# Reordering the last batch of a fused attention and feed-forward kernel

**Profiler page.** How to read it: one execution, slowest core, us unless ns; L and a number is a source line. 1 busy time by engine, 2 the same in 40 slices (tenths; PEclk the granted TensorE clock), 3 DMA queues, 4 the chain that set the end, 5 groups by cost and what they waited for, 6 DMA issues and landing times.

```text
span 443.7 us, 6876 instructions
## 1 busy us (share of the span) xinstructions
PE 390.8 (88%) x2309; PEld 242.0 (55%) x2309; DVE 377.1 (85%) x822; ACT 229.0 (52%) x367; POOL 111.5 (25%) x162
## 2 busy tenths in 40 slices
PE   2897357786999999999999999999999999989796
PEld 0543242442675568554955486538654775558355
DVE  3989999899987998889888988898889967996764
ACT  1688634653627652676247732765285527650540
POOL 1031813043040413133131413060506030412200
PEclk9899579898999999999999999999999999999999
DMA  7992020000010000100010001000100010000101
GB/s 277 371 301 95 0 95 2 1 0 0 1 35 15 0 1 1 47 0 0 0 47 0 0 0 47 0 0 0 47 0 0 0 44 7 0 1 0 49 0 48
DMA packets 13537, 17.02 MB, mean 38 GB/s; under 512 B 440, under 2 KB 12240, under 8 KB 13264
## 3 DMA queue, kind: packets, MB, share of 16 engines
q1 hardware_dynamic: 13520, 16.80, 11.1%
HBM read 12.59 MB, written 4.21 MB: 38 GB/s over the span
## 4 chain that ended last, share of the span: by engine, by line
PE 64%; DVE 24%; ACT 5%; issue 5%; DMA 1%; SPq 0%; DVEq 0%; ACTq 0%
PE ring L1075 18%; PE ring L1122 16%; PE rows L1145 11%; PE ring L1131 6%; PE ring L1105 6%; PE turn L1044 3%; DVE wraw L754 3%; PE rows L1085 2%; DVE hidden_all L761 2%; ACT hidden_all L497 2%; DVE gsum L828 1%; DMA recur<-in_L_attn_w_in_dram 1%; DVE stats L640 1%; DVE recur L712 1%; PE turn L1095 1%
## 5 line engine op out<-in xcount | busy, mean ns | idle before, releaser
L1122 PE MATMUL ring<-ffn_in,wguT 128*128 128x512 f16 x512 | 117.5, 382 | 14.9 <-DVE wraw L754 10.7
L1122 PEld LDWEIGHTS ring<-ffn_in,wguT 128*128 128x128 bf16 x512 | 48.9, 99 | 78.3 <-ACT wraw L491 12.7
L1075 PE MATMUL ring<-h_hi,win_hi 128*128 128x512 f16 x160 | 61.1, 382 | 1.0 <-DVE h_lo L671 0.9
L1075 PE MATMUL ring<-h_lo,win_hi 128*128 128x512 f16 x160 | 60.9, 381 | 0.0
L1075 PE MATMUL ring<-h_hi,win_lo 128*128 128x512 f16 x160 | 60.9, 381 | 0.0
L1145 PE MATMUL rows<-wprojT,hidden_all 128*128 128x256 bf16 x512 | 60.1, 273 | 0.7 <-DVE hidden_all L761 0.6
L491 ACT ACTIVATE wraw<-ring,now_f 128x512 f32<-128x512 f32 x64 | 43.9, 686 | 28.2 <-PE ring L1122 28.2
L754 DVE SCALAR_TENSOR_TENSOR wraw<-ring,now_f,wraw 128x512 f32<-128x512 f32 x64 | 47.5, 742 | 9.6 <-PE ring L1122 8.4
L1145 PEld LDWEIGHTS rows<-wprojT,hidden_all 128*128 128x128 f16 x512 | 49.3, 98 | 9.0 <-DVE hidden_all L761 3.5
L497 ACT ACTIVATE hidden_all<-wraw 128x512 f16<-128x512 f32 x64 | 40.0, 625 | 13.0 <-DVE wraw L754 13.0
L761 DVE TENSOR_TENSOR hidden_all<-wraw,hidden_all 128x512 f16<-128x512 f32 x64 | 44.8, 700 | 0.9
(11 more groups left out here) (172 smaller groups left out, 657.6 us busy)
## 6 DMA issues: line engine op xcount, KB each, us to landing
x_all<-in_L_attn_x_dram SPq DMA_DIRECT2D x8, 512.0 KB, 9.7
out_dram<-x_all SPq DMA_DIRECT2D x7, 512.0 KB, 2.9
wraw<-in_L_ffn_w_gate_up_dram SPq DMA_DIRECT2D x1, 2048.0 KB, 14.0
gates<-gate_rows_dram SPq DMA_DIRECT2D x2, 1024.0 KB, 5.7
ffn_in<-in_L_wmod_dram SPq DMA_DIRECT2D x3, 512.0 KB, 8.5
recur<-in_L_attn_w_in_dram SPq DMA_DIRECT2D x1, 1280.0 KB, 6.2
wraw<-in_L_ffn_w_proj_dram SPq DMA_DIRECT2D x1, 1024.0 KB, 15.8
out_dram<-x_all SPq DMA_DIRECT2D x2, 256.0 KB, 2.2
```

The source lines that it names most:

```text
L1075: mm = pe.matmul(ring[n % 4][:, :], w, r[:, h, :], start=(k == 0), stop=(k == 5))
L1122: mm = pe.matmul(ring[2 * ((m + 1) % 2) + which][:, :], wguT[:, h, at:at + P], r[:, h, :], start=(k == 0), stop=(k == 3))
```

**Starting point.**

| | before |
|---|---|
| median of 3 runs | 447.7 us (446.62 to 448.32) |
| the profiled execution's own time | 446.64 us |
| its span | 443.7 us |
| TensorE matmul (PE) busy | 390.8 us (88%) |
| VectorE (DVE) busy | 377.1 us (85%) |
| ScalarE (ACT) busy | 229.0 us (52%) |
| GpSimd (POOL) busy | 111.5 us (25%) |
| chain that ended last | PE 64%, DVE 24%, ACT 5%, issue 5% |
| the two stores of the last batch | 256 KB each, 2.2 us from issue to landing (median) |

**Task.**

```python
h = _layernorm(x) * (1 + ca) + sa
x = x + ga * attention(h, w_in, w_out)
h = _layernorm(x) * (1 + cb) + sb          # the second layer norm
# the feed-forward ("second") layer
gu = h @ ternary(w_gate_up).T              # 256 -> 2 x 1024
gate, up = split(gu)
hid = silu(gate) * up
hn = hid * rsqrt(mean(hid * hid) + eps)    # over the 1024 hidden features
x = x + gb * (hn @ ternary(w_proj).T)      # 1024 -> 256
```

**Patch.** On TensorE, in the last batch, four of the eight transposes of the second layer norm's result now stand behind the sums of squares of batch 6, then come eight matmuls of batch 6's third down tile, then the other four transposes, then the rest of that down projection. VectorE normalises a half and then adds up the diagonals of two tiles, twice. In the tail, each of the four token tiles has a PSUM bank of its own for the down projection (`last_bank`); blocks 0 to 5 of tiles 0 and 1 are summed ahead of the sums of squares, and the rest follows them. VectorE waits for and scales each tile by itself; tiles 2 and 3 are added and stored singly.

```diff
+        last_bank = rows[0:2] + ring[2:4]
+        LAST_TILES = ((0, 2), (2, 1), (3, 1))
...
-            for n in range(2):
+            for n, (first, count) in enumerate(LAST_TILES):
+                at = slice(first, first + count)
                 sp.wait_ge(last_out, n + 1)
-                sp.dma_start(x_rows[B - 1][:, 2 * n:2 * n + 2], x_all[:, B - 1, 2 * n:2 * n + 2]).then_inc(stored, 16)
-            sp.wait_ge(stored, 16 * (B + 1))
+                sp.dma_start(x_rows[B - 1][:, at], x_all[:, B - 1, at]).then_inc(stored, 16)
+            sp.wait_ge(stored, 16 * (B - 1 + len(LAST_TILES)))
...
-            hidden_squares(f - 1)
             for n in range(2):
-                normalise(1, f, xn2, range(2 * n, 2 * n + 2), after=n, signal=True)
+                tiles = range(2 * n, 2 * n + 2)
+                normalise(1, f, xn2, tiles, after=n, signal=True)
+                hidden_squares(f - 1, tiles)
...
             hidden_squares(f)
-            for n in range(2):
-                scale_ffn(f, range(2 * n, 2 * n + 2))
-                dve.wait_ge(f_scaled, f * NT + 2 * n + 2)
-                xs = x_all[:, f, 2 * n:2 * n + 2]
-                dve.tensor_tensor(xs, xs, ffn_g[:, 2 * n:2 * n + 2], ALU.add).then_inc(last_out, 1)
+            dve.wait_ge(hrs_ok, f + 1)
+            for first, count in LAST_TILES:
+                for t in range(first, first + count):
+                    dve.wait_ge(down_ps, f * NT + t + 1)
+                    scale_tile(f, t, last_bank[t][:, 0:D])
+                dve.wait_ge(f_scaled, f * NT + first + count)
+                xs = x_all[:, f, first:first + count]
+                dve.tensor_tensor(xs, xs, ffn_g[:, first:first + count], ALU.add).then_inc(last_out, 1)
...
+            def down_part(f, t, m, dst):
+                for part in range(2):
+                    mm = pe.matmul(dst, hid_hl[:, m, t, part], wprojT[:, m, :],
+                                   start=(m == 0 and part == 0), stop=(m == NH - 1 and part == 1))
+                if m == NH - 1:
+                    mm.then_inc(down_ps, 1)
...
-            down(B - 2, (2, 3))
             for n in range(2):
                 pe.wait_ge(ln_xn[1], B + n)
                 turn_tokens(xn2, t2_ps, range(2 * n, 2 * n + 2))
+                if n == 0:
+                    down(B - 2, (2,), range(NH // 2))
+            down(B - 2, (2,), range(NH // 2, NH))
+            down(B - 2, (3,))
             for m in range(NH):
                 if m == 1:
                     pe.wait_ge(hms_ok, B - 1)
                 gate_up(B - 1, m)
-            down(B - 1, (0,))
+            f = B - 1
+            pe.wait_ge(lo_ok, f * NH + NH - 2)
+            for t in range(2):
+                for m in range(NH - 2):
+                    down_part(f, t, m, last_bank[t][:, 0:D])
+            pe.wait_ge(lo_ok, f * NH + NH)
             square_sums(0)
             square_sums(1)
-            down(B - 1, (1, 2, 3))
+            for t in range(NT):
+                for m in range(NH - 2 if t < 2 else 0, NH):
+                    down_part(f, t, m, last_bank[t][:, 0:D])
```

More of the change, by code:

```diff
@@ L762, in low, with hidden_squares @@
                                   hid_hl[:, m, :, 0], ALU.subtract).then_inc(lo_ok, 1)
-            def hidden_squares(f):
-                for t in range(NT):
+            def hidden_squares(f, tiles=range(NT)):
+                for t in tiles:
                     if t % 2 == 0:
@@ L774, in hidden_squares, with scale_tile, scale_ffn @@
                         accum_out=hid_ms[:, t:t + 1])
-                ins.then_inc(hms_ok, 1)
-            def scale_ffn(f, tiles=range(NT)):
+                if tiles[-1] == NT - 1:
+                    ins.then_inc(hms_ok, 1)
+            def scale_tile(f, t, src):
+                g = gate_of(f, 1).rearrange("p b d -> p (b d)")
+                dve.scalar_tensor_tensor(ffn_g[:, t], src, hid_rs[:, t:t + 1], g, ALU.mult,
+                                         ALU.mult).then_inc(f_scaled, 1)
+            def scale_ffn(f):
                 dve.wait_ge(hrs_ok, f + 1)
-                for t in tiles:
+                for t in range(NT):
                     if t % 2 == 0:
                         dve.wait_ge(down_ps, f * NT + t + 2)
-                    g = gate_of(f, 1).rearrange("p b d -> p (b d)")
-                    dve.scalar_tensor_tensor(ffn_g[:, t], rows[t // 2][:, (t % 2) * D:(t % 2 + 1) * D],
-                                             hid_rs[:, t:t + 1], g, ALU.mult, ALU.mult).then_inc(f_scaled, 1)
+                    scale_tile(f, t, rows[t // 2][:, (t % 2) * D:(t % 2 + 1) * D])
             def first_ln(b):
@@ L1134, in square_sums, with down @@
                 mm.then_inc(gram_ps, 1)
-            def down(f, tiles):
+            def down_part(f, t, m, dst):
[4 more added lines that the diff above has]
+                    mm.then_inc(down_ps, 1)
+            def down(f, tiles, parts=range(NH)):
                 for t in tiles:
-                    n = t // 2
-                    k = 0
-                    for m in range(NH):
+                    for m in parts:
                         if t == 0 and m in (0, NH - 2, NH - 1):
@@ L1143, in down @@
                             pe.wait_ge(lo_ok, f * NH + done)
[L1144 to L1149, removed]
+                        down_part(f, t, m, rows[t // 2][:, (t % 2) * D:(t % 2 + 1) * D])
             def turn_weights(n0, n1):
```

**Estimate beforehand.** TensorE was taken to bound the kernel at both changed places, in the last batch after the loop. Gains of 2.3 us and 1.4 us, 3.7 us together, gave a forecast of 444.0 us, range 442.4 to 445.9.

**After the run.** The edit saved 1.3% of the run time.

| | before | after |
|---|---|---|
| median | 447.4 us (445.85 to 448.32, 6 runs) | 441.19 us (438.92 to 443.58, 6 runs) |
| ratio | | 0.9867, 95% interval 0.9831 to 0.9903 |
| the profiled execution's own time | 446.64 us | 443.58 us |
| its span | 443.7 us | 441.1 us |
| start of the last output projection | 399.80 us | 401.67 us |

The kernel became faster, by more than was forecast. Times in the tables are read from the traces; a span is printed to 0.1 us, so what is counted to its end is no finer than that. The profiled execution of the changed kernel is the slowest of its six: it came 1.87 us later to the last output projection, in code that the change does not touch. So the two traces are compared from that matmul on, which starts the last batch's own stretch. There the changed kernel gained 43.90 - 39.43 = 4.47 us.

What follows compares the result with a forecast made beforehand.

Steps and rivals of the forecast that it cites:

- the tail: Last batch, from the last sums of squares to the end: 1.3 us shorter, plus perhaps 0.1 from a smaller last store.
- the first place: Last batch, layer norm and transposes ahead of the last expand part: the last wait ends 2.3 us earlier than 411.56.
- ScalarE's copy of the scales: Before the last expand part: moves from 408.27 to near 409.2 and is then the last wait.
- The last 24 down matmuls: TensorE, before the last expand part: 2.6 us, ending at about 411.5 just as that part can start, so no cost.
- I count 1.3 us in all: Tail: 40 instead of 48 matmuls, one scaling and one half-size add after the last matmul, less some given back by VectorE.
- A smaller last store may give 0.1: End of the tail: the smaller last store may save 0.1 us.
- VectorE's work on the third tile: Tail: VectorE, busy with tile three, gives some of the gain back, leaving 1.3 us in all.
- The sum is 2.3 + 1.4 = 3.7 us: Whole last batch: 2.3 us from layer norm and transposes plus 1.4 us from the tail, 3.7 us in total.

**Why the prediction was right in direction and too small in size.**

- **Direction and mechanism.** It said that the transposes of the second layer norm and the tail of the last batch lie on the path that sets the end, and that both get shorter. They do: from the start of the last output projection to the end the changed kernel took 39.43 us instead of 43.90, a gain of 4.47 us, and that is the main cause of the measured outcome. With the layer norm and transposes (the first place) changed alone that stretch was 2.41 us shorter, with the tail changed alone 2.02 us.
- **First place.** Forecast 2.3 us, with ScalarE's copy of the scales as the last wait, ready 9.4 us after that output projection began. Measured: VectorE's modulation waited for that copy, and began after 9.39 us; the expand part came 2.50 us earlier. The gain hangs on VectorE's order: with the squares put first again and all else as changed, TensorE stood idle for 1.64 us and the end came 1.69 us later. The last 24 down matmuls were forecast to cost nothing, and the trace shows no cost: the expand part starts 0.07 us after the end of VectorE's last step ahead of it in both kernels (413.88 after 413.81, 413.25 after 413.18).
- **Tail, the undersized terms.** "I count 1.3 us in all" measured 1.52 us from the last sums of squares to the last add, and 0.08 us more ahead of them. "A smaller last store may give 0.1" measured 0.37 us. The pieces: with 48 instead of 40 matmuls behind the sums of squares the end came 0.85 us later, and with the last two tiles added and stored together 0.58 us later. The other 0.5 us of the tail's 1.97 are what both of these runs kept, a wait and a bank for each tile, or an overlap of the pieces; no run took that away alone. The prediction called VectorE's work on the third tile a cost that gives some of the gain back; in fact VectorE and TensorE came to the last tile within 0.13 us of each other, so the single add sat in time that would in part have been a wait (0.28 us of it when the last two tiles were added together).
- **The step that failed.** "The sum is 2.3 + 1.4 = 3.7 us": measured 2.50 + 1.97 = 4.47 us, so the tail was taken 0.6 us too small and the first place 0.2. This alone would not have left the range: 447.4 - 4.47 = 442.9 us. The rest of the step is that the sum was taken off the median of before as if the executions of both kernels were otherwise alike. They were not: 441.19 us lies another 1.7 us lower (the interval of the measured ratio, 0.9831 to 0.9903, just holds the 0.990 that 4.47 us would be), and that time is in no stretch that the traces compare. Eight profiled executions, of seven kernels, reached the last output projection anywhere from 399.48 to 401.67 us, and the two of the changed kernel lay 2.19 us apart. Their granted clock differs only in the first 120 us. A range that allowed for this scatter would have reached lower.
- **What stays open.** The changed kernel timed a second time gave 441.85 us against 447.06 (21 runs), again more than 4.47 us. Scatter by chance is not a good account of this excess. Take the stretch from the start of the last output projection, as traced, off the span of every single execution: with the first place as it was (before, and tail alone) 17 of 40 executions leave 402.4 to 403.1 us, the other 23 at most 401.8 us, mean 400.2. With both orders of the first place changed (the changed kernel twice, the first place alone, and the two kernels with a part of the tail put back) none of 30 leaves more than 401.7 us, and their mean is 400.2 as well. So in these 70 executions what goes beyond the traces is the 17 long ones, which the kernels with the new first place did not have; the mean granted clock of these was 0.957 to 0.962. None of the 17 was profiled, so whether they lose their time ahead of that output projection or behind it, at the pause of TensorE that the change takes away for instance, is not shown. In the profiled executions of before and of the tail alone, neither of them long, the granted clock stayed at 1.00 in that pause. For the six runs of before in the first comparison no spans are on record.

**What to carry to other kernels.**

When two engines hand halves to each other at the end of a kernel, change both orders: here TensorE's new order brought 0.63 us of 2.50 by itself, because VectorE delivered too late for it. Cut a last step into pieces where the producer and the consumer finish at nearly the same time, and keep both the earlier matmuls and the single stores, since either one taken away cost 0.6 to 0.85 us. Before a small range is put around a small gain, see how much the kernel's time varies from execution to execution, and compare single executions and not medians alone: here the medians hid that 17 long executions, all with the old first place, make the excess.

**What the runs showed of the hardware that was not expected.**

The same instructions took 399.48 us in one execution and 401.67 us in another, with a granted clock that differed only in the first 120 us; from there on it was 1.00 in all eight profiles, and from the start of the last output projection to the end of the last add these two executions agreed to 0.02 us (37.27 and 37.29). The Trainium skill, page "TensorE: Matmul & The Clock Gate", section on the clock gate (Part 1), says that the number of matmuls run at the low clock varies between runs of one kernel. The trace agrees that the low clock does not fall alike: from 10 to 20 us the granted clock was 0.83 in the first profile of the changed kernel and 1.00 in the second. The same section puts the penalty of the ramp at under 1% of a typical kernel's span. The 2.19 us of 441 between two executions are within that, but they are a difference and not the whole penalty; over 21 executions of the kernel before, the spans went from 441.5 us at a mean granted clock of 0.980 to 447.0 us at 0.957, 1.2% apart.

The 128 KB store landed in 1.7 us, the 256 KB one in 2.2 us. The Trainium skill, page "DMA: Bandwidth & Descriptors", section "Anatomy of one DMA", has about 2.0 us as the fixed part of a transfer, told of GpSimd's path. These stores are issued by SyncE, and the whole smaller one took less than that, so the figure is too high for them. The last store's size is worth something: with one store of 256 KB in place of two of 128 KB, 0.39 us more lay between the last add and the end of the span.
